# Mamba block and FP4 feed-forward on one core: statistics of the second layer norm on ScalarE, another order of the first loads, and single places for the weight pieces

### What is the reference?

```python
# x: (4, 1024, 256) fp32; W_in (1024, 256); d_inner 512, d_state 16; FFN 704
def attn(x):                                   # a selective state-space layer
    xi, z = split(x @ W_in.T)
    u = silu(causal_conv4(xi) + conv_b)
    B, C = split(u @ W_x.T)
    delta = softplus(u @ W_dt.T + b_dt)
    h_t = exp(delta_t * A) * h_{t-1} + u_t * delta_t * B_t
    y = (C_t . h_t + u * D) * silu(z)
    return y @ W_out.T
def fp4_linear(x, w):                          # blocks of 16 along the last dim
    return quant_dequant(x) @ quant_dequant(w).T
def ffn(x):
    return fp4_linear(silu(fp4_linear(x, w_gate)) * fp4_linear(x, w_up), w_down)
x = x + attn(layernorm(x))
x = x + ffn(layernorm(x))                      # this is the second layer norm
```

### What was edited?

- The residual add of the attention part also writes the sum of each row (`accum_out`). ScalarE makes the negated mean of it and then, with one Square activation, the sum of squared deviations. GpSimd takes (sum + 256 eps) to the power -0.5, so that the normalised chunk is smaller by a factor of 16 (`NORM`); the block scales are linear in it, and the factor is put back with `scaled` in `negate`. bn_stats and bn_aggr stay for the first layer norm alone, and the second one's GpSimd operations are three and not four.
- The load of the constants is split: the identity (128 columns) comes ahead of W_in, the masks come behind W_in and the first weight pieces, and the part of `cst` that only holds scan results is no longer loaded. TensorE waits at the start for the identity alone. ScalarE splits W_in in slot -18, ahead of tile 0's normalising (it was behind it, in slot -14); VectorE's half is in slot -16.
- Each weight piece has a line with a slot of its own in every engine's `step`; there is no fixed rhythm of two pieces to a slot any more.
- All the other lines of all the `step` functions stand in another order too, and many lags are moved by one slot (`gate_up` 1 and 2 from -6 to -7, for instance).

```diff
@@ constants and slots
+NORM = float(DM) ** 0.5
+NLOAD = CONSTS["q_one"][1]
-FIRST_SLOT, LAST_SLOT = -16, 52
+FIRST_SLOT, LAST_SLOT = -18, 51
...
+        def scaled(q, n):
+
+            return NORM if q == "x" and n >= WX else 1.0
@@ block.sync
             sp.dma_start(xf[:], x_v[0]).then_inc(xf_in.sem, 16)
-            sp.dma_start(cst[:], consts).then_inc(consts_in.sem, 16)
+            sp.dma_start(ident, consts[:, 0:P]).then_inc(ident_in.sem, 16)
             sp.dma_start(win_raw, w_in_t).then_inc(win_in.sem, 16)
             sp.dma_start(qsrc["x"][:], w_gu_v[0]).then_inc(wx_in.sem, 16)
             sp.dma_start(qsrc["h"][:], w_down_v[0]).then_inc(wh_in.sem, 16)
+            sp.dma_start(cst[:, P:NLOAD], consts[:, P:NLOAD]).then_inc(consts_in.sem, 16)
             sp.dma_start(wbc_t[:], w_bc_t).then_inc(wproj_in.sem, 16)
@@ block.tensor, step
-                if (i := gu_piece(s, -13, 0)):
-                    transpose_gu(i, (0, 0, 0, 0, 0, 0, 0, 0, 0, 1, 1, 1)[i.n])
+                if s == -14:
+                    transpose_gu(Piece(0), 0)
...
+                if s == -12:
+                    transpose_gu(Piece(3), 0)
+                if s == -8:
+                    transpose_gu(Piece(10), 1)
...
-                if (k := chunk(s, -6)):
-                    free(s, (out_ready, -3), (h_mul[1], -5))
-                    if k.n == 1:
-                        pe.wait_ge(*wd_set.done(1))
-                    gate_up(k, 1)
+                if (k := chunk(s, -7)):
+                    free(s, (out_ready, -4), (h_mul[1], -6))
+                    if k.n == 1:
+                        pe.wait_ge(*wd_set.done(1))
+                    gate_up(k, 1)
...
-            pe.wait_ge(*consts_in.done(0))
+            pe.wait_ge(*ident_in.done(0))
@@ block.scalar
+            def chunk_mean(k):
+                act.wait_ge(*x1_set.done(k.n))
+                act.activation(x1_mean[:, k.n:k.n + 1], x1_sum[:, k.n:k.n + 1], ACT.Copy, scale=-1.0 / DM).then_inc(mean_set.sem, 1)
+
+            def chunk_squares(k):
+
+                act.wait_ge(*mean_set.done(k.n))
+                if k.n:
+                    act.wait_ge(*stats[1].done(k.n - 1))
+                act.activation(squares[:], xr[k.j][:, k.c, :], ACT.Square, bias=x1_mean[:, k.n:k.n + 1],
+                               accum_out=x1_square[:, k.n:k.n + 1]).then_inc(stats[1].sem, 1)
...
-                if s == -14:
-                    split_win()
+                if s == -18:
+                    split_win()
...
+                if (k := chunk(s, -9)):
+                    chunk_mean(k)
...
+                if (k := chunk(s, -9)):
+                    chunk_squares(k)
@@ block.vector
-                dve.tensor_tensor(xr[k.j][:, k.c, :], xr[k.j][:, k.c, :], tr_b[1][:, 0:DM], ALU.add).then_inc(x1_set.sem, 1)
-
-            def chunk_stats(k):
-                dve.wait_ge(*x1_set.done(k.n))
-                ln_stats(1, k.n, xr[k.j][:, k.c:k.c + 1, :])
+                dve.scalar_tensor_tensor(xr[k.j][:, k.c, :], tr_b[1][:, 0:DM], 1.0, xr[k.j][:, k.c, :], ALU.mult, ALU.add,
+                                         accum_out=x1_sum[:, k.n:k.n + 1]).then_inc(x1_set.sem, 1)
@@ block.gpsimd
+            def chunk_scale(k):
+
+                pool.wait_ge(*stats[1].done(k.n))
+                if k.n:
+                    pool.wait_ge(*normed[1].done(k.n - 1))
+                pool.tensor_tensor(lnt[1][:, 0, :], x1_square[:, k.n:k.n + 1], ln_c[:, 3, 0:1], ALU.add).then_inc(lnfac[1].sem, 1)
+                pool.wait_ge(*lnfac[1].done(k.n, 1))
+                pool.tensor_tensor(lnt[1][:, 1, :], lnt[1][:, 0, :], ln_c[:, 1, 0:1], ALU.pow).then_inc(lnfac[1].sem, 1)
+                pool.wait_ge(*lnfac[1].done(k.n, 2))
+                pool.tensor_tensor(lnt[1][:, 3, :], x1_mean[:, k.n:k.n + 1], lnt[1][:, 1, :], ALU.mult).then_inc(lnfac[1].sem, 1)
```

More of the change, by code:

```diff
@@ new lines, in step @@
+                if (t := tile(s, -11)):
+                    free_t(t.n, db_set)
+                    project(t, ME + 2, 0, False, z_ps[2])
+                if (t := tile(s, -13)):
+                    free_t(t.n, conv[2])
+                    project(t, ME + 0, 0, False, z_ps[0])
+                if s == -10:
+                    transpose_gu(Piece(7), 0)
+                if (k := chunk(s, -10)):
+                    free(s, (hq_set, -5), (xq_set, -7), (ut_set, -10), (h_set, -9))
+                    chunk_state(k)
@@ new lines, in step @@
+                if s == -9:
+                    transpose_gu(Piece(9), 1)
+                if (t := tile(s, -11)):
+                    free_t(t.n, cmask[0], cmask[1], cmask[2])
+                    project(t, ME + 3, 1, False, z_ps[3])
+                if (k := chunk(s, -7)):
+                    free(s, (h_mul[0], -7), (h_mul[2], -6))
+                    gate_up(k, 2)
+                if s == -14:
+                    transpose_gu(Piece(1), 0)
+                if (t := tile(s, -15)):
+                    free_t(t.n - 1, gz_set[2])
+                    transpose_x(t, 0)
@@ new lines, in step @@
+                if (t := tile(s, -12)):
+                    project_bc(t, 2, 0)
+                if (k := chunk(s, -11)):
+                    free(s, (h_set, -10), (hq_set, -5), (xq_set, -7), (ut_set, -10))
+                    chunk_transpose(k)
+                if (t := tile(s, -14)):
+                    free_t(t.n, conv[0])
+                    project(t, 2, 0, False, x_ps[2])
+                if (t := tile(s, -15)):
+                    free_t(t.n - 1, gz_set[3])
+                    transpose_x(t, 1)
@@ new lines, in step @@
+                if s == -12:
+                    transpose_gu(Piece(4), 0)
+                if (t := tile(s, -12)):
+                    project_bc(t, 3, 0)
+                if (k := chunk(s, -10)):
+                    free(s, (hq_set, -5), (m_set, -10), (x1_set, -9))
+                    chunk_out(k)
+                if s == -12:
+                    transpose_gu(Piece(5), 0)
+                if (k := chunk(s, -8)):
+                    free(s, (ut_set, -11), (h_set, -10), (hq_set, -5), (xq_set, -7))
+                    transpose_xq(k)
@@ L837, in step @@
             def step(s):
-                if (t := tile(s, -10)):
+                if s == -12:
+                    magnitude("h", 0)
+                if (t := tile(s, -12)):
+                    keep_tail(t, 3, 1)
+                if (k := chunk(s, -4)):
+                    copy_hq(k)
+                if (k := chunk(s, -7)):
+                    magnitude("x", WX + k.n)
+                if (t := tile(s, -10)):
+                    copy_db(t, 0)
+                if (t := tile(s, -9)):
+                    weigh_u(t, 2)
@@ new lines, in step @@
+                if (k := chunk(s, -9)):
+                    state_high(k)
+                if (t := tile(s, -12)):
+                    conv_tap(t, 3, 1)
+                if (t := tile(s, -14)):
+                    tile_norm(t)
+                if s == -7:
+                    gu_high(Piece(11))
+                if s == -10:
+                    negate("x", 7)
+                if (t := tile(s, -10)):
+                    gate_z(t, 2, 0)
+                if (t := tile(s, -13)):
+                    keep_tail(t, 1, 1)
@@ new lines, in step @@
+                if s == -10:
+                    gu_high(Piece(6))
+                if (t := tile(s, -10)):
+                    weigh_u(t, 3)
+                if (k := chunk(s, -5)):
+                    magnitude("h", WH + k.n)
+                if s == -9:
+                    magnitude("x", 8)
+                if s == -13:
+                    magnitude("x", 2)
+                if s == -11:
+                    gu_high(Piece(2))
+                if s == -12:
+                    magnitude("x", 3)
@@ new lines, in step @@
+                if (t := tile(s, -10)):
+                    gate_z(t, 3, 1)
+                if (t := tile(s, -13)):
+                    conv_tap(t, 1, 1)
+                if s == -8:
+                    gu_high(Piece(9))
+                if s == -13:
+                    negate("x", 2)
+                if s == -12:
+                    negate("h", 0)
+                if (k := chunk(s, -6)):
+                    gate(k, 1)
+                if (k := chunk(s, -7)):
+                    negate("x", WX + k.n)
@@ new lines, in step @@
+                if s == -14:
+                    negate("x", 0)
+                if (k := chunk(s, -8)):
+                    chunk_norm(k)
+                if s == -14:
+                    magnitude("x", 0)
+                if s == -9:
+                    negate("h", 1)
+                if s == -11:
+                    gu_high(Piece(3))
+                if s == -8:
+                    magnitude("h", 1)
+                if s == -12:
+                    negate("x", 3)
+                if (t := tile(s, -13)):
+                    keep_tail(t, 2, 0)
@@ new lines, in step @@
+                if s == -11:
+                    magnitude("x", 5)
```

(212 more changed lines are left out.)

557 lines of the change are left out of this document (238 added, 319 removed).

### What does the profiler show before the change?

One profiled execution on the slowest core, in us unless ns is written; L12 is line 12 of the kernel. 1 busy time (PEld: TensorE's weight loads), 2 busy tenths in 40 slices (PEclk: granted clock), 3 DMA queues, 4 the chain that ended last, 5 costly groups with the idle time before them and its releaser, 6 DMA issues.

```text
span 577.5 us, 10630 instructions
## 1 busy us (share of the span) xinstructions
PE 526.7 (91%) x3318; PEld 468.2 (81%) x3318; DVE 504.7 (87%) x1185; ACT 349.6 (61%) x788; POOL 275.1 (48%) x373
## 2 busy tenths in 40 slices
PE   1667778999999999999999999999999999999885
PEld 1455568879988898989988898889888998899774
DVE  5889897999799988998799979999899879888873
ACT  4367657755696448755785558745865577345331
POOL 1255535634465346634564345633763426644641
PEclk9976999999999999999999999999999999999997
DMA  7120210100000100010000100010000000000000
GB/s 277 54 80 20 73 38 1 46 2 8 12 20 19 56 19 19 19 54 13 20 10 19 56 20 19 19 56 20 19 10 18 21 10 20 20 27 11 20 11 27
DMA packets 16232, 18.55 MB, mean 32 GB/s; under 512 B 1584, under 2 KB 15536, under 8 KB 15920
## 3 DMA queue, kind: packets, MB, share of 16 engines
q1 hardware_dynamic: 16176, 17.87, 9.6%
HBM read 13.67 MB, written 4.19 MB: 31 GB/s over the span
## 4 chain that ended last, share of the span: by engine, by line
PE 75%; DVE 11%; issue 7%; ACT 6%; POOL 1%; ACTq 0%; DVEq 0%; POOLq 0%
PE ffn L481 18%; PE proj L392 13%; PE ffn L503 12%; PE tr L464 8%; PE proj L406 5%; PE y L448 4%; PE tr L456 2%; PE tr L488 2%; PE tr L423 2%; DVE u L1004 2%; PE tr L432 1%; PE tr L434 1%; PE tr L470 1%; ACT hq_hi L818 1%; PE y L450 1%
## 5 line engine op out<-in xcount | busy, mean ns | idle before, releaser
L1437 POOL TENSOR_TENSOR xq_sum<-xq_sum,xq_neg 128x256 f32<-128x256 f32 x44 | 36.6, 831 | 149.4 <-DVE xq_sum L1162 84.8
L812 ACT ACTIVATE sg<-ffn 128x256 f32<-128x256 f32 (+1 forms) x96 | 34.4, 359 | 89.4 <-PE ffn L481 89.2
L1431 POOL TENSOR_TENSOR hq_nrm<-hq_src,hq_inv 128x704 f32<-128x704 f32 x34 | 50.4, 1483 | 48.2 <-DVE hq_inv L1140 48.2
L1004 DVE SCALAR_TENSOR_TENSOR u<-proj,prm,u 128x511 f32<-128x511 f32 (+2 forms) x96 | 70.5, 734 | 2.1 <-ACT u L670 1.6
L1437 POOL TENSOR_TENSOR hq_sum<-hq_sum,hq_neg 128x704 f32<-128x704 f32 x34 | 48.0, 1411 | 35.6 <-DVE hq_sum L1162 35.6
L481 PE MATMUL ffn<-wgu_hi,xq_hi 128*128 128x512 f32 (+1 forms) x192 | 62.0, 404 | 0.8 <-DVE wd_lo L1190 0.8
L464 PE MATMUL tr<-wout_t,yg 128*128 128x256 f32 x256 | 61.0, 381 | 0.0
L392 PE MATMUL proj<-xn_hi,win_hi 128*128 128x512 f32 x128 | 45.4, 437 | 13.9 <-DVE u L1004 4.9
L481 PE MATMUL ffn<-wgu_hi,xq_lo 128*128 128x512 f32 (+1 forms) x192 | 56.5, 375 | 0.0
L481 PE MATMUL ffn<-wgu_lo,xq_hi 128*128 128x512 f32 (+1 forms) x192 | 56.4, 375 | 0.0
L464 PEld LDWEIGHTS tr<-wout_t,yg 128*128 128x128 f32 x256 | 46.2, 190 | 5.0
(11 more groups left out here) (167 smaller groups left out, 1540.8 us busy)
## 6 DMA issues: line engine op xcount, KB each, us to landing
xf<-in_x SPq DMA_DIRECT2D x8, 512.0 KB, 3.7
xr<-in_x SPq DMA_DIRECT2D x32, 128.0 KB, 2.1
out<-xr SPq DMA_DIRECT2D x32, 128.0 KB, 1.7
xq_src<-in_w_gu SPq DMA_DIRECT2D x12, 128.0 KB, 2.0
cst<-in_consts SPq DMA_DIRECT2D x1, 1176.0 KB, 6.4
u<-in_w_in_t SPq DMA_DIRECT2D x1, 1024.0 KB, 8.4
hq_src<-in_w_down SPq DMA_DIRECT2D x2, 352.0 KB, 5.8
wout_t<-in_w_out_t SPq DMA_DIRECT2D x1, 512.0 KB, 9.4
```

Source lines behind the costliest of these rows:

```text
L812: act.activation(sg[:, 256 * g:256 * g + GW[g]], ffn_b[g % 2][:, 0:GW[g]], ACT.Silu).then_inc(sg_set[g].sem, 1)
L1004: dve.scalar_tensor_tensor(dst, proj_b[b][:, 0:TILE - i], param("conv_w")[:, k:k + 1], dst, ALU.mult, ALU.add).then_inc(conv[m].sem, 1)
L1431: pool.tensor_tensor(qnrm[q][:], qsrc[q][:], qinv[q][:].unsqueeze(2).broadcast_to([P, QSH[q], BLK]), ALU.mult).then_inc(q_norm[q].sem, 1)
L1437: pool.tensor_tensor(qsum[q][:], qsum[q][:], qneg[q][:].unsqueeze(2).broadcast_to([P, QSH[q], BLK]), ALU.mult).then_inc(q_done[q].sem, 1)
```

### What were the times without the change?

| | |
|---|---|
| time, median of 3 (lowest, highest) | 579.95 us (579.47, 581.39) |
| profiled execution: time, span | 579.32 us, 577.5 us |
| PE busy | 526.7 us (91%) |
| PE weight loads busy | 468.2 us (81%) |
| DVE busy | 504.7 us (87%) |
| ACT busy | 349.6 us (61%) |
| POOL busy | 275.1 us (48%) |
| DMA share of 16 engines | 9.6% |

### What was expected?

TensorE was taken to bound 200 to 300 us and VectorE the filling of the pipeline; 3 + 2.5 + 2 - 1 = 6.5 us off 579.95 us, predicted 573.5 us, range 565 to 582 us.

### Did it help?

The kernel now needs 4.0% more time.

The changed kernel took 604.31 us (median of 4 runs, 598.49 to 605.67) against 579.71 us for the kernel before (579.33 to 581.39). The ratio is 1.040 with a 95% interval of 1.033 to 1.047: slower by 24.6 us, where 573.5 us was predicted.

A forecast was written before the change was run, and what follows sets the result against it.

The forecast's parts named there:

- an earlier W_in: Start: W_in split first in ScalarE's order, 1.1 MB of masks behind it; 3 us back of 4.1 us.
- the statistics: Second norm, some seven chunks while VectorE is the limit: 0.58 us spared per chunk, at most 4 us, counted 2.5 us.
- the weight pieces: Single places let the same work fill gaps where TensorE starves, 4.70 us in 60 to 80 us; counted 2 us.
- new small waits: Steady part, whose order of work is changed too: 1 us lost, set against the gains.
- TensorE alone sets the pace: 200 to 300 us: TensorE busy 99.03 of 100 us at full clock, so VectorE time spared there is worth nothing.
- The way to the other side: TensorE waits 0.3 us more in each of 32 chunks, about 10 us, giving 584 us; slower by over 0.3%: 0.16.

### Why was the prediction wrong?

The prediction was 573.5 us, as a sum of 3 us for an earlier W_in, 2.5 us for the statistics, 2 us for the weight pieces, less 1 us for new small waits. The kernel took 604.31 us against 579.71 us.

**The main cause is a collision of VectorE with GpSimd that the new order brings about, and it makes up about 17 of the 24.6 us.** Once in a tile VectorE makes two scans (z_lo, z_hi) and two small products (into q0f, 16x512 and 16x64), and GpSimd multiplies z_hi and z_lo. The changed order puts VectorE's q0f products right behind the z_hi scan, where GpSimd starts its products. VectorE's products have both inputs in SBUF, and so have GpSimd's; each waited until the other's was through. The q0f products went from 0.75 and 0.21 us to 1.61 and 1.15 us in the mean of the eight tiles, and behind them in VectorE's list stands xn_lo, the low half of the next tile's input to the projection, for which TensorE then waited 5.0 us in tile 1 and 1.65 us in each of the tiles 3 to 7. With GpSimd's two products cut to 8 of 512 columns and every order as it was, the changed kernel took 587.3 us; with nothing changed but the q0f products put ahead of the z_lo scan, 587.98 us. The period of a tile fell from 65.6 to 63.7 us both times (63.4 us in the kernel before). The Trainium skill, page "SBUF — State Buffer", section "SBUF: two separate sides", says that a VectorE operation with two inputs in SBUF and a GpSimd operation that reads SBUF share a pair of ports as an exclusive lock: whichever starts first has it for its whole instruction. The traces agree: q0f, started 0.09 us behind GpSimd's z_hi product (315.42 and 315.33 us), took 1.74 us where it takes 0.67 us when nothing meets it. In the kernel before, with only the q0f products moved behind the scans, q0f started 0.19 us ahead of GpSimd's product in a steady tile and took 0.77 us, GpSimd's product 2.68 us for 1.29 us, and the kernel took 581.52 us for 580.74 us.

Point by point:

- *From 200 to 300 us TensorE alone sets the pace, and what VectorE is spared there is worth nothing.* True as far as it went, but only one side of it was drawn. TensorE was busy 99.03 of 100 us and VectorE 90.37: less VectorE time is worth nothing, more of it soon costs. Over the tile VectorE has room; in the stretch of the scans it has next to none, and 1.8 us more in the q0f pair surfaced as 1.65 us of TensorE's waiting.
- *1 us for new small waits in the steady part.* This is the step that failed most. Durations were carried over from the rows of before as if they belonged to the instruction. They belong to the instruction and to what GpSimd does at the time. The steady part cost 12.3 us (six tiles of 2.0 us), and with the q0f products ahead of the z_lo scan 1.6 us. The same move takes most of the 13.8 us lost before chunk 3: the kernel is only 3.2 us late there, and TensorE's wait for xn_lo of tile 1 is 2.6 us instead of 5.0 us. With GpSimd's products cut instead, the profiled execution was 7.3 us late at chunk 3, after 27.3 us at half clock (17.1 us in the other), so the share of the collision in the start is less sure than in the steady tiles. The way to the other side that the prediction named, new waits of TensorE of 0.3 us in every chunk, was the right kind, with 584 us where 604 us came.
- *W_in split first gives 3 us back.* It gave nothing. W_in was issued at 2.18 us in both kernels and landed 8.4 us later before and 7.4 us later after, so it came only 1 us sooner for 1.1 MB less ahead of it (792 KB moved behind it, the rest no longer loaded). ScalarE stood waiting for it until 9.58 us, with the normalising of tile 0, which had started at 8.79 us, now behind it. VectorE started the first xn_lo at 16.2 us instead of 14.9 us, and TensorE the first projection at 18.9 us instead of 16.4 us, as the transposes of a weight piece now stand ahead of it and waited until 18.6 us. The kernel before with the new statistics and the new loads took 587.96 us, with the statistics alone 585.67 us: no gain, and intervals that overlap.
- *The statistics bring 2.5 us where VectorE is the limit, and ScalarE and GpSimd have room.* In the old order the sign was wrong. With the new statistics alone the kernel took 585.67 us against 580.74 us. Where VectorE was taken to be the limit nothing moved: the residual adds of chunks 1 and 2 start at 83.5 and 94.1 us in both kernels. ScalarE has room on average (61% busy) but not between the decay factors and db (its copy of delta times B, for which TensorE waits), where mean, squares and the read of the accumulator add 0.9 us; TensorE's wait for db grew from 0.48 to 1.19 us, and the period from 63.4 to 64.2 us. In the changed kernel the squares stand in the same stretch, ahead of a table load, but TensorE's only wait for db there is one of 1.2 us at the start, before 130 us; so this cost doesn't show in its steady tiles, and what the statistics cost there was not tried.
- *The weight pieces fill gaps, 2 us.* They were not tried alone. From 60 to 80 us TensorE was idle for 5.04 us where it had been 4.70 us, and its waits at the transposes of the gate and up pieces came to 7.9 us in five waits up to 130 us, where there had been one of 0.8 us. They are 7.9 us with the q0f products early as well, so they are no part of the collision. Other waits shrank meanwhile (the one for d_rep, ahead of the first decay factors, from 4.3 to 1.4 us). With the q0f collision out of the way the changed kernel is still 3.2 us late at chunk 3, so no gain from the pieces shows.
- The clock was left out of the sum. The changed kernel has 30.7 us at half clock at the start for 20.5 us before. With filler products on TensorE in its waits ahead of the last two of the three stretches both went, chunk 3 came 3.5 us earlier, and the time was 603.04 us: a small part of the loss.

What stays open is the remainder: the changed kernel without the collision (587.3 and 587.98 us) is still some 7 to 8 us slower than the kernel before. In the trace with the q0f products early 3.2 us of it stand before chunk 3, 1.6 us in the steady tiles and 2.0 us behind chunk 27. Which of the statistics, the loads, the weight pieces and the other moved lines cost them was not separated; the 5 us that the statistics cost alone came by the wait for db, which this trace doesn't have between 120 and 540 us.

### What carries over to other kernels?

A change of order on VectorE or GpSimd changes durations, not only places: before a reordering is costed, set the two engines' lists side by side and look for operations with two SBUF inputs that will now start together, above all ahead of something that TensorE waits for. Short operations are the ones at risk, as they wait for the whole of a long one: here a product of 0.21 us took 1.29 us. Where the two must meet, let the engine that has time come second; and look for room in the stretch where new work will stand, as an engine at 61% can still hold the one wait that matters.

### What did the runs show of the hardware that was not expected?

- A product over 16 partitions and 64 columns was held as long as a large one: 1.15 us in the mean for 0.21 us alone, so 0.94 us longer, as the product over 16 partitions and 512 columns was (1.61 for 0.67 us).
- Which of the two engines pays was settled by 0.1 to 0.2 us in the start. The one that pays can be held by more than one operation: GpSimd's z_hi product was held for 1.39 us, past two q0f products (0.98 us) and into the operation behind them.
- An `accum_out` is an instruction of its own in the trace: 79 ns on VectorE, 188 ns on ScalarE, where the Square over 256 columns itself takes 501 ns. That and a mean of 199 ns make 0.89 us on ScalarE in each chunk for the 0.58 us that VectorE was spared.
- TensorE at half clock for 13.7 us while it was busy all the time, after a few waits of 0.5 to 1.85 us; with the longest of them and the 5.0 us wait of tile 1 filled, the clock stayed at full. With the q0f products early the same three waits (0.47, 0.62, 1.85 us) came up to 87.3 us, and the clock stayed at full without fillers.
